# Gated delta-rule attention with a ternary feed-forward gate: another order of the stages on four engines

**Profiler page.** How to read it: one execution, slowest core, us unless ns; L and a number is a source line. 1 busy time by engine, 2 the same in 40 slices (tenths; PEclk the granted TensorE clock), 3 DMA queues, 4 the chain that set the end, 5 groups by cost and what they waited for, 6 DMA issues and landing times. The chain is left out here.

```text
span 1228.0 us, 21471 instructions
## 1 busy us (share of the span) xinstructions
PE 1153.3 (94%) x7202; PEld 839.4 (68%) x7202; DVE 804.8 (66%) x1622; ACT 610.5 (50%) x1269; POOL 642.9 (52%) x1231
## 2 busy tenths in 40 slices
PE   3776999999999999999999999999999999788998
PEld 2543667676768686777777777767777767675665
DVE  6453758686858585858585858686867676464433
ACT  1342546464647473737374747464646565322111
POOL 5035465656564747383838383747474756551400
PEclk9677989999999999999999999999999999999999
DMA  3111111212121211212121211222111211300111
GB/s 105 55 52 44 53 45 53 62 53 63 53 62 53 59 56 52 64 48 67 46 52 53 62 53 45 70 46 69 45 53 48 56 48 52 106 18 5 39 47 47
DMA packets 99096, 66.26 MB, mean 54 GB/s; under 512 B 76528, under 2 KB 84016, under 8 KB 98992
## 3 DMA queue, kind: packets, MB, share of 16 engines
q1 hardware_dynamic: 87643, 44.01, 13.2%
q10 hardware_dynamic: 11349, 20.93, 5.6%
HBM read 54.03 MB, written 10.88 MB: 53 GB/s over the span
## 5 line engine op out<-in xcount | busy, mean ns | idle before, releaser
L441 PE MATMUL bank<-xnT,wt 128*128 128x512 f32 x640 | 310.5, 614 | 18.7 <-ACT gr L706 10.3
L1050 POOL TENSOR_TENSOR blkt<-blkU,blkB 128x126 f32<-128x126 f32 (+22 forms) x496 | 195.3, 394 | 95.8 <-DMA blkB<-diag 58.2
L798 DVE SCALAR_TENSOR_TENSOR taps<-taps,cwt 128x511 f32<-128x511 f32 (+2 forms) x288 | 217.9, 761 | 21.7 <-ACT taps L652 17.1
L1053 POOL TENSOR_TENSOR blkU<-blkU,blkt 128x126 f32<-128x126 f32 (+22 forms) x496 | 209.8, 423 | 38.9
L441 PEld LDWEIGHTS bank<-xnT,wt 128*128 128x128 f32 x640 | 116.2, 196 | 119.9 <-issue 97.0
L519 PE MATMUL bank<-wot,OT 128*128 128x256 f32 x512 | 128.0, 395 | 0.0
L674 ACT ACTIVATE th<-bank 128x512 f32<-128x512 f32 x64 | 38.2, 597 | 145.5 <-PE bank L441 145.5
L519 PEld LDWEIGHTS bank<-wot,OT 128*128 128x128 f32 x512 | 96.3, 198 | 12.1 <-issue 0.5
L1059 POOL TENSOR_TENSOR rk<-kx,nhalf 128x4 f32<-128x4 f32 x16 | 16.3, 1018 | 166.7 <-DVE kx L826 166.7
L846 DVE SCALAR_TENSOR_TENSOR PT<-bank,rk,PT 128x512 f32<-128x512 f32 x64 | 48.0, 750 | 77.5 <-PE bank L503 77.5
L1079 POOL TENSOR_TENSOR Kh<-Kn,wk 128x512 f32<-128x512 f32 x48 | 50.2, 1048 | 92.0 <-PE bank L604 86.3
(11 more groups left out here) (186 smaller groups left out, 2270.7 us busy)
## 6 DMA issues: line engine op xcount, KB each, us to landing
wt<-in_wa ACTq DMA_DIRECT2D x31, 512.0 KB, 3.5
wot<-in_wo SPq DMA_DIRECT2D x16, 512.0 KB, 3.5
blkB<-diag SPq DMA_DIRECT2D x16, 512.0 KB, 3.9
diag<-BP SPq DMA_DIRECT2D x64, 64.0 KB, 2.0
blkU<-in_cst SPq DMA_DIRECT2D x16, 256.0 KB, 2.7
tri_d<-blkU SPq DMA_DIRECT2D x16, 256.0 KB, 2.0
U<-tri_d SPq DMA_DIRECT2D x128, 32.0 KB, 2.1
wt<-in_wa ACTq DMA_DIRECT2D x15, 256.0 KB, 2.9
```

The costliest lines, as they stand in the source:

```text
L441: mm = pe.matmul(bank(name)[:, :], wt[:, t if t < 6 else t - 4, kk, :], xnT[:, kk, bass.ds((n // NG) * SEQ, SEQ)], start=(kk == 0), stop=( ...
L798: dve.scalar_tensor_tensor(a[:, d:SEQ], b[:, 0:SEQ - d], cwt[:, t, 3 - d:4 - d], a[:, d:SEQ], ALU.mult, ALU.add).then_inc(C["conv"].sem, 1)
L1050: pool.tensor_tensor(t, col, row, ALU.mult).then_inc(sub.sem, 1)
L1053: pool.tensor_tensor(u, u, t, ALU.subtract).then_inc(sub.sem, 1)
```

**Starting point.**

- median of 3 runs: 1236.89 us (1236.5 to 1238.34)
- profiled execution: its own time: 1229.84 us
- profiled execution: span of the trace: 1228.0 us, mean granted TensorE clock 0.968
- TensorE matmuls busy: 1153.3 us (94%)
- TensorE weight loads busy (beside matmuls): 839.4 us (68%)
- VectorE busy: 804.8 us (66%)
- GpSimd busy: 642.9 us (52%)
- ScalarE busy: 610.5 us (50%)

**Computes.**

```python
xn = _layernorm(x)
qkv = silu(causal_dwconv(xn @ qkv_w.T, conv_w))          # 16 q, 4 k, 4 v heads of 128
q, k = _l2norm(q) * DK**-0.5, _l2norm(k)
alpha, beta = exp(log_sigmoid(xn @ gk_w.T) / 16), sigmoid(xn @ b_w.T)
def step(S, (q_t, k_t, v_t, a_t, b_t)):                   # per head, over time
    S = S * a_t
    delta = (v_t - einsum('bhk,bhkv->bhv', k_t, S)) * b_t
    S = S + einsum('bhk,bhv->bhkv', k_t, delta)
    return S, einsum('bhk,bhkv->bhv', q_t, S)
o = o * rsqrt(mean(o * o) + EPS) * out_norm_w * silu(xn @ g_w.T)
s = o.reshape(B, S, H * DV) @ o_w.T
h = sigmoid(xn @ quant(w1).T) * (xn @ quant(w2).T)         # quant: ternary weights
return x + s * silu(h @ quant(w3).T)
```

**Change tried.** Only the four lists of stages change. No stage is added, dropped or rewritten. The ring of PSUM banks is formed from TensorE's list, so some stages use other banks.

```diff
 ORDER = dict(
     pe="""
-        P0 Ra3 P1 Rb3 P2 Rc3 SK Lc0 TK E0 Ld0 E1 E2 GR Le0 TV P3 GT Lf0 Lc1 E3 P4 Rb0 OT0 P5 Rd0 Ld1
-        Rc0 OT1 OUT0 Le1 Ra1 OT2 OUT1 Rb1 QR1 Lf1 Rc1 OT3 G0 Rd1 OUT2 G1 G2 SQ0 Ra2 SQ1 SQ2 OUT3 SQ3
-        G3 Rb2 QK0 QK1 Rc2 QK2 QR2 QK3 QR3 Rd2""".split(),
+        P0 Ra3 P1 Rb3 P2 Rc3 SK Lc0 TK E0 Ld0 E1 E2 GR Le0 TV P3 GT Lf0 Lc1 E3 P4 Rb0 Ld1 OT0 Rd0
+        Rc0 Le1 P5 OT1 Ra1 OUT0 OT2 OUT1 Rb1 Lf1 Rc1 QR1 OT3 G0 Rd1 OUT2 SQ0 G1 SQ1 SQ2 G2 SQ3 Ra2
+        OUT3 QK0 QK1 QK2 Rb2 QK3 QR2 G3 Rc2 Rd2 QR3""".split(),
     act="""
-        P0 P1 Rb3 H0 SK P2 Rc3 Lc0 TK E0 H1 Ro3 E1 E2 GS Le0 P3 TV Lf0 E3 FS0 Rb0 H2 Lc1 FS1 P4 H3
-        FS2 Rc0 P5 Le1 FS3 Rb1 H4 QR1 H5 G0 SQ0 SQ1 Rc1 G1 G2 Lf1 SQ2 Ro0 SQ3 Ro1 G3 Rb2 Rc2 Ro2 QR2
+        P0 P1 Rb3 H0 SK Rc3 P2 Lc0 TK E0 Ro3 H1 E1 E2 GS Le0 P3 TV Lf0 E3 Lc1 FS0 Rb0 H2 FS1 Rc0 P4
+        H3 FS2 P5 Le1 H4 Rb1 FS3 QR1 H5 SQ0 G0 SQ1 Ro0 SQ2 Rc1 Lf1 G1 Ro1 SQ3 G2 Rb2 G3 QR2 Rc2 Ro2
         QR3""".split(),
     dve="""
-        Ra3 Ca0 Cb0 Cc0 Ca1 H0 Lt Cb1 Cc1 SK Ld0 H1 Rs3 Ca2 Cb2 FN Cc2 GT BB0 BB1 BB2 BB3 Ca3 OT0 H2
-        Cb3 Cc3 Ld1 Rd0 H3 OT1 Ca4 Cb4 Ra1 OUT0 OT2 Cc4 OUT1 Ca5 H4 Cb5 Cc5 H5 OT3 G0 Rd1 OUT2 G1
-        Rs0 Ra2 G2 OUT3 SQ3 Rs1 QK0 G3 QK1 QK2 QK3 Rd2 Rs2""".split(),
+        Ra3 Ca0 Cb0 Cc0 Ca1 H0 Lt SK Cb1 Cc1 Ld0 H1 Rs3 Ca2 FN Cb2 Cc2 GT BB0 BB1 BB2 BB3 Ca3 Ld1 H2
+        Cb3 Cc3 Rd0 OT0 H3 OT1 Ra1 Ca4 Cb4 OUT0 Cc4 OT2 OUT1 Ca5 Cb5 Cc5 H4 H5 OT3 G0 Rd1 Rs0 OUT2
+        SQ3 G1 Ra2 G2 OUT3 QK0 QK1 Rs1 QK2 QK3 G3 Rd2 Rs2""".split(),
     pool="""
-        Rk0 SK Rk1 FN Rk2 IV0 IV1 IV2 QR1 QR2 QR3""".split())
+        Rk0 SK FN Rk1 Rk2 IV0 IV1 IV2 QR1 QR2 QR3""".split())
```

**After the run.** The edit hardly moved the run time (+0.34%).

The changed kernel takes 1241.38 us (median of 20 runs, 1235.27 to 1245.82), the kernel before 1236.89 us (median of 20 runs); the ratio is 1.0034, 95% interval 1.0018 to 1.005. The change makes the kernel slower by 0.34%. The profiled execution took 1241.61 us; that of before (1229.84 us) was faster than every one of its 20 timed runs (lowest 1231.49 us), so the two spans differ by more than the medians.

The account below looks back on a forecast made before the run. TensorE was taken to set the pace mid-run, waiting only 0.7 us on others. 1236.9 us less about 10 us, between 7 seen and 14 possible from clock drops, with no new wait, gave 1227 us, range 1219 to 1240 us.

Parts of the forecast that it names:

- The lower clock behind the square sums: Output projection behind SQ1 and SQ2: 3.66 us against 1.97 us at the lower clock; removing such losses gains about 10 us.
- The four drops of 1.7 us: Slow output projections behind SQ1 and SQ2 in some iterations of the profile before, some 7 us together.
- the guess: Timed runs took 7 us longer than the profiled one, perhaps by more such clock drops, up to 14 us together.
- I count no new wait: VectorE's and ScalarE's stages ahead of SQ0 end about 2 us early; banks are read in time; no wait added.
- GpSimd's and VectorE's moves lie off the path: The reordered stages on GpSimd and VectorE were claimed not to affect the time; no size was given.
- The rival that was named: Interleaved SQ0 to SQ3 lower the clock nearly every iteration: some 8 more 1.7 us drops, about 1249 us; chance slower 0.18.

**Why the prediction was wrong.**

**The lower clock behind the square sums: right.** The prediction read one loss in the kernel before: behind the one-column matmuls the clock fell to its lower level in some iterations, and an output projection took 3.66 us instead of 1.97 us. In the changed kernel no output projection is slow any more (the longest matmul 382 ns, 774 ns before) and the granted clock is 1.00 in the middle of the run. With the square sums moved alone, and all else as before, the kernel took 1230.6 us, ratio 0.996 (0.9942 to 0.9978). The forecast put this gain at 10 us, between 7 us seen in the profile and 7 more guessed from the slower timed runs; about 5 us were measured. The four drops of 1.7 us are in the profile, but the guess was too large: the mean granted clock was 0.966 to 0.967 in later timed runs of the kernel before and 0.968 in the profiled one, which by an estimate from these figures is worth 1 to 3 us. The Trainium skill ("TensorE: Matmul & The Clock Gate", section "What's actually happening") says that the clock follows how busy the engine has been recently, and calls the low level the idle one. This trace agrees only in part: TensorE waited for nobody and had just run the one-column matmuls when the clock fell (0.57 and 0.58 of full speed in the two stretches of 2 us from 600 us, a mean of both levels).

**"I count no new wait", and "GpSimd's and VectorE's moves lie off the path": wrong, and this is the step that failed.** TensorE waited 0.9 us for other engines in the middle of the old run and 9.8 us in the same stretch of the new one. The main cause is GpSimd's list. The key scaling Rk1 was put behind the power FN, and so came to run beside VectorE's product BB, of which one operation then took 1.26 us instead of 0.42 us in 14 of 16 iterations. BB's result goes through the memory to GpSimd's inversion, and behind that stands GpSimd's query decay; that decay, late, held up ScalarE's exponential, an output copy and a PSUM bank, and in five iterations TensorE waited 0.9 us for the copy and 0.4 us for the bank. With GpSimd's two stages alone put back, the time fell from 1241.4 to 1233.5 us (ratio to the kernel before 0.9988 instead of 1.0034). The trace kept of it, of its slowest run, has 0.9 us left of those two waits, but 12.5 us of waits for the store of the inverses, the second cost below. In two other orders, with the last gate projection moved ahead, the same step back took 1244.3 to 1237.1 us and 1250.3 to 1229.9 us, each pair on one chip. With the inversion made 2.2 us shorter and the orders as changed, the time fell to 1221.6 us, although BB was as slow as before; that run also sent the store of the inverses out ahead of the next weights in most iterations. The Trainium skill ("SBUF — State Buffer", section "Who interferes with whom") states that a VectorE instruction with two SBUF inputs contends with a GpSimd instruction that reads SBUF; these traces agree, with 0.42 and 1.26 us for the same operation.

**A second cost, also not counted, is the load behind the last gate projection (G3).** The last gate projection was moved behind the scores. It is the last to use the weights, so the next 512 KB of weights were now fetched some 1.15 us ahead of the store of the inverted blocks, and that store landed in 3.0 to 4.5 us instead of 2.0 us; TensorE waited up to 1.2 us for it, 3.4 us in all, in three iterations. With both the last gate projection ahead of the scores again and GpSimd's two stages put back, and one gate of VectorE placed so that no bank waits for it, the kernel took 1229.9 us, ratio 0.992 (0.9902 to 0.9939). This is the time of the square sums moved alone (1230.6 us): the two costs together are the whole loss, and they were larger than the gain. Against the changed kernel the key sums took 7.4 us less from first to last, and the part behind them 3.4 us less. The sizes of the two costs do not add simply: the gate projection moved ahead without GpSimd's stages made the kernel slower still (1250.3 us), because it hands the first projection the bank that waits for GpSimd, and what the transfers cost alone was not measured.

**The rival that was named did not happen.** The fear was that the longer stretch of half one-column matmuls would lower the clock in nearly every iteration, 1249 us (eight drops of 1.7 us on 1236.9 us would make 1250.5). The clock stayed at 1.00 there. The kernel became slower by another road.

**Why it was missed.** By its words the prediction followed VectorE's and ScalarE's stages as far as TensorE's next need of them, and put GpSimd off the path. A duration on VectorE that depends on what GpSimd does beside it, and a loop that goes VectorE, memory, GpSimd, ScalarE and back to TensorE nearly an iteration later, were not followed.

**What stays open.** In the five long iterations the reload of the diagonal blocks was also issued 1.1 to 1.8 us later behind the last of its stores. In the ten traces 34 such stores took 2.8 to 3.9 us instead of 2.1 us, and beside every one of them ran a 16 KB transfer of an instruction queue; six of the stores that landed in 2.1 us met such a transfer, and only in their last 0.5 us. Where BB was slow this happened in four or five iterations of a kernel, with GpSimd's stages put back in one, and in the kernel before in three, where it cost no wait of note. So the late BB seems to cost twice, by its 0.85 us and by moving the store into that transfer; this is read from the traces, and no run was made to test it. The part behind the last key sums is 7.6 us longer in the profile of the changed kernel, with a granted clock of 0.66 from 1060 to 1080 us; other runs with nearly the same order had 0.8 to 1.0 there and took 229 to 233 us for that part. The changed kernel with one stage of ScalarE put back had, in a run of 1231.55 us, key sums as long as the changed kernel's (947.4 and 947.9 us); its other runs took up to 1242.84 us. How much of the 4.5 us between the medians lies behind the key sums is therefore not known.

**What to carry to other kernels.**

When an engine is busy nearly all the time and its own loss is 0.5%, the slack of the other engines is what a new order spends: follow each moved stage round its whole loop, through the transfers, until it meets the busy engine again. Look at what a moved GpSimd stage will run beside on VectorE, and at which transfers a moved last use of a buffer sets off. Keep a gain that can be isolated (here the separated square sums, 0.4%) apart from reorderings that come with it.

**What the runs showed of the hardware.**

- One VectorE product with both inputs in SBUF took 1.26 us instead of 0.42 us when it started 0.06 us behind a GpSimd operation of 1.04 us.
- A 256 KB store landed in 2.0 to 2.5 us when the last weight load had been issued 2.5 us or more ahead of it (in four cases 2.6 to 4.5 us, each with an instruction transfer beside it), and in 2.9 to 4.7 us when a 512 KB load on another queue had been issued 0.7 to 1.2 us ahead.
- The last of four 64 KB stores landed in 2.1 us, and in 2.8 to 3.9 us in the 34 cases in which a 16 KB transfer of an instruction queue ran beside it.
- A wait of 2.19 us of TensorE was followed by a granted clock of 0.81 and 0.50 over 4 us (four matmuls of a projection spread over 2.89 instead of 1.96 us); waits of 0.9 and 0.4 us in the changed kernel were followed by no fall.
